# Graph network on one core: 20 of 49 blocks of typed rows made during the in-degree count

## The edit

The typed rows of node blocks 0 to 19 are made in the first program block: after every fourth or fifth histogram step of the in-degree count TensorE gets the three pieces of work of a block at once, ScalarE evicts them and stores the rows through its own queue. The count's loop on TensorE is unrolled, and waits for the node features first. The slot loop makes blocks 20 to 48 only, from its first steps on. SyncE's queue starts the edge-feature copy after the node features have landed, and the copy is written as pieces of 25 rows, alternating between the two halves of the tensor. TensorE waits for the evictions of the last early block ahead of the two small transpositions after the count. The functions that make a block's rows are moved, not changed (the removed copies are cut here).

```diff
--- before.py
+++ after.py
@@ -375,6 +375,57 @@
         def along_t(v, n):
             return v.rearrange("p (g t) -> p g t", t=TU).unsqueeze(2).to_broadcast([P, TG, n, TU])
 
+        EARLY = 20
+
+        def turned(act, b, b0):
+
+            act.wait_ge(s_xT, b + 1)
+            if b >= b0 + 2:
+                act.wait_ge(s_m, b - 1)
+            act.copy(xTs[b % 2], ps[2][:, 0:P]).then_inc(s_xTe, 1)
+
+        def relus(act, b, b0):
+
+            act.wait_ge(s_m, b + 1)
+            if b >= b0 + 2:
+                act.wait_ge(s_z, b - 1)
+            for t in range(T):
+                made = act.activation(mTs[b % 2][:, t * P:(t + 1) * P], ps[3][:, t * P:(t + 1) * P], ACT.Relu,
+                                      bias=beT[:, t:t + 1])
+            made.then_inc(s_me, 1)
+
+        def rows_out(act, b):
+
+            act.wait_ge(s_z, b + 1)
+            at_least(act, s_mst[b % MZ], 16 * (b // MZ))
+            act.copy(zrows[b % MZ][:, 0:T * D], ps[4][:, 0:T * D]).then_inc(s_ze, 1)
+            act.copy(zrows[b % MZ][:, T * D:KINDS * D].rearrange("p (k c) -> p k c", k=2),
+                     psum[:, 6 * 512:8 * 512].rearrange("p (k c) -> p k c", k=2)[:, :, 0:T * D]).then_inc(s_ze, 1)
+
+        def turn_x(pe, b, b0):
+
+            if b > b0:
+                pe.wait_ge(s_xTe, b)
+            pe.transpose(ps[2][:, 0:P], X[:, b * D:(b + 1) * D], ident).then_inc(s_xT, 1)
+
+        def messages(pe, b, b0):
+
+            pe.wait_ge(s_xTe, b + 1)
+            if b > b0:
+                pe.wait_ge(s_me, b)
+            for t in range(T):
+                made = pe.matmul(ps[3][:, t * P:(t + 1) * P], weT[:, t * D:(t + 1) * D], xTs[b % 2], start=True, stop=True)
+            made.then_inc(s_m, 1)
+
+        def typed_out(pe, b):
+
+            pe.wait_ge(s_me, b + 1)
+            at_least(pe, s_ze, 2 * b)
+            for t, to in enumerate((ps[4], ps[6], ps[7])):
+                made = pe.matmul(to[:, 0:T * D], mTs[b % 2][:, t * P:(t + 1) * P], wnT[:, (t + 1) * T * D:(t + 2) * T * D],
+                                 start=True, stop=True)
+            made.then_inc(s_z, 1)
+
         in_count = ps[5][:, 0:NB]
         out_count = ps[5][:, 64:64 + NB]
 
@@ -401,7 +452,10 @@
                 sp.dma_start(edge_fields[tail, :].rearrange("(p u) r -> p (u r)", u=U), fillf).then_inc(s_pads, 16)
                 sp.dma_start(edge_feats[tail, :].rearrange("(p u) r -> p (u r)", u=U), fille).then_inc(s_pads, 16)
                 sp.dma_start(by_place[E:BROWS, :], fillf[0:BROWS - E, 0:NF]).then_inc(s_pads, 16)
-                sp.dma_start(edge_feats[FRONT:FRONT + E, :], attr).then_inc(s_feats, 16)
+                sp.wait_ge(s_x, 32)
+                assert E % (2 * 25) == 0
+                sp.dma_start(edge_feats[FRONT:FRONT + E, :].rearrange("(a b r) f -> b a (r f)", a=2, r=25),
+                             attr.rearrange("(a b r) f -> b a (r f)", a=2, r=25)).then_inc(s_feats, 16)
                 spots = marks.rearrange("(p c) o -> p (c o)", p=P)
                 width = MARKS // P
                 for c0 in range(0, width, U * FE):
@@ -459,6 +513,16 @@
                 act.wait_ge(s_wT, T + T * (T + 1) + 2)
                 act.copy(w3ew[:, :], ps[6][0:FE, 0:D]).then_inc(s_wTe, 1)
                 act.wait_ge(s_x, 32)
+                for j in range(EARLY + 2):
+                    if j < EARLY:
+                        turned(act, j, 0)
+                    if 1 <= j < EARLY + 1:
+                        relus(act, j - 1, 0)
+                    if j >= 2:
+                        b = j - 2
+                        rows_out(act, b)
+                        act.wait_ge(s_ze, 2 * b + 2)
+                        act.dma_start(typed_msgs[b * P:(b + 1) * P, :], zrows[b % MZ]).then_inc(s_mst[b % MZ], 16)
 
             @block.tensor
             def _(pe):
@@ -477,17 +541,24 @@
                 pe.wait_ge(s_wTe, T + 4)
 
 
-                def ins(i, more=TB):
-                    for j in range(more):
-                        hist_sum(pe, in_count, i * TB + j, j % 2, opens=isinstance(i, int) and i + j == 0,
-                                 closes=isinstance(i, int) and i * TB + j == HB - 1)
-                in_steps(pe, PAIRS, ins)
-                ins(PAIRS, DST_REST)
+                pe.wait_ge(s_x, 32)
+                done = 0
+                for n in range(HB):
+                    hist_sum(pe, in_count, n, n % 2, opens=n == 0, closes=n == HB - 1)
+                    while done < (n + 1) * (EARLY + 2) // HB:
+                        if done < EARLY:
+                            turn_x(pe, done, 0)
+                        if 1 <= done < EARLY + 1:
+                            messages(pe, done - 1, 0)
+                        if done >= 2:
+                            typed_out(pe, done - 2)
+                        done += 1
 
                 pe.wait_ge(s_tot, 1)
                 pe.matmul(ps[2][:, 0:NB], before[:, :], indeg, start=True, stop=True).then_inc(s_pref, 1)
                 pe.matmul(ps[2][:, 64:64 + NB], ones[:, :], indeg, start=True, stop=True).then_inc(s_pref, 1)
                 pe.wait_ge(s_end, 1)
+                pe.wait_ge(s_ze, 2 * EARLY)
                 pe.transpose(ps[4][0:NB, 0:P], ends, ident).then_inc(s_endT, 1)
                 pe.transpose(ps[4][0:NB, P:2 * P], steps_, ident).then_inc(s_endT, 1)
                 pe.wait_ge(s_past, 1)
@@ -982,8 +1053,8 @@
                 sp.dma_start(same_row[:, 0:CHUNKS].rearrange("o (p j) -> (o p) j", j=JB), same[0:CP, :]).then_inc(s_same_st, 16)
                 sp.dma_start(same_row[:, CHUNKS:OVR], zeros[0:1, :]).then_inc(s_same_st, 16)
                 for n in range(GB):
-                    if 3 <= n < NB + 3:
-                        b = n - 3
+                    b = EARLY + n - 3
+                    if EARLY <= b < NB:
                         sp.wait_ge(s_ze, 2 * b + 2)
                         sp.dma_start(typed_msgs[b * P:(b + 1) * P, :], zrows[b % MZ]).then_inc(s_mst[b % MZ], 16)
                     if n == MARK_LOAD:
@@ -1142,77 +1213,40 @@
                     at_least(act, s_slot_st[k], 16 * (n // 2))
                     act.copy(tabs[:, k, 0:3, :], ps[k][:, 0:3 * SLOTS].rearrange("p (r g) -> p r g", r=3)).then_inc(s_slot_e, 1)
 
...
                 for n in range(GB + 1):
                     if n < GB:
                         pick(n)
                     if n >= 1:
                         store(n - 1)
-                        if n - 1 < NB:
-                            turned(n - 1)
-                    if 2 <= n < NB + 2:
-                        message(n - 2)
-                    if 3 <= n < NB + 3:
-                        rows(n - 3)
+                    b = EARLY + n
+                    if EARLY <= b - 1 < NB:
+                        turned(act, b - 1, EARLY)
+                    if EARLY <= b - 2 < NB:
+                        relus(act, b - 2, EARLY)
+                    if EARLY <= b - 3 < NB:
+                        rows_out(act, b - 3)
 
             @block.tensor
             def _(pe):
                 def outs(j0, j1):
                     for j in range(j0, j1):
                         hist_sum(pe, out_count, HB + j, (HB + j) % 2, opens=j == 0, closes=j == HB - 1)
...
                 outs(0, AHEAD)
                 for n in range(GB):
                     k = n % 2
-                    if n < NB:
-                        turn(n)
+                    b = EARLY + n
+                    if b < NB:
+                        turn_x(pe, b, EARLY)
                     pe.wait_ge(s_sb_st, n + 1)
                     pe.wait_ge(s_slw_st, n + 1)
                     at_least(pe, s_slot_w, n - 1)
                     for r, st in enumerate((sl_st, sb_st, w_st)):
                         last = pe.transpose(ps[k][:, r * SLOTS:(r + 1) * SLOTS], st[:, k * SLOTS:(k + 1) * SLOTS], ident)
                     last.then_inc(s_slot_T, 1)
-                    if 1 <= n < NB + 1:
-                        message(n - 1)
-                    if 2 <= n < NB + 2:
-                        rows(n - 2)
+                    if EARLY <= b - 1 < NB:
+                        messages(pe, b - 1, EARLY)
+                    if EARLY <= b - 2 < NB:
+                        typed_out(pe, b - 2)
                     outs(*shares[n])
```

More of the change, by code:

```diff
@@ L1143, in store @@
                     act.copy(tabs[:, k, 0:3, :], ps[k][:, 0:3 * SLOTS].rearrange("p (r g) -> p r g", r=3)).then_inc(s_slot_e, 1)
[L1145 to L1163, removed]
                 for n in range(GB + 1):
@@ L1181, in outs @@
                         hist_sum(pe, out_count, HB + j, (HB + j) % 2, opens=j == 0, closes=j == HB - 1)
[L1182 to L1199, removed]
                 outs(0, AHEAD)
```

## What the kernel has to compute

```python
def _L0_gnn_ref(node_feature, W_e, b_e, W_n, b_n, edge_src, edge_dst, edge_type, node_type):
    src = node_feature[edge_src]
    parts = [jax.nn.relu(node_feature)]
    for t in range(n_types):
        msg = jax.nn.relu(src @ W_e[t].T + b_e[t])
        msg = jnp.where((edge_type == t)[:, None], msg, jnp.zeros((), msg.dtype))
        parts.append(jax.ops.segment_sum(msg, edge_dst, num_segments=N))
    agg = jnp.concatenate(parts, axis=1)
    updated = jnp.zeros((N, out_dim), node_feature.dtype)
    for t in range(n_types):
        o = agg @ W_n[t].T + b_n[t]
        updated = jnp.where((node_type == t)[:, None], o, updated)
    return updated + node_feature
...
x = _layernorm(x + _L0_gnn_ref(x, ..., src, dst, edge_type_3, node_type_3), axis=-1)
x = _layernorm(x + _L1_gnn_ref(x, ..., edge_index, edge_weight), axis=-1)
x = _layernorm(x + _L2_gnn_ref(edge_index, x), axis=-1)
x = _layernorm(x + _L3_gnn_ref(x, edge_attr_64, src, dst, 6250, ...), axis=-1)
```

## Baseline

| | before |
|---|---|
| time, median of 3 runs | 5077.31 us (5074.22 to 5079.03) |
| profiled execution | 5080.29 us |
| its span | 5078.5 us |
| TensorE busy | 3739.1 us (74%) |
| VectorE busy | 3254.1 us (64%) |
| ScalarE busy | 1314.2 us (26%) |
| GpSimd busy | 1974.3 us (39%) |
| edge-feature copy, issue to landing | 162.0 us |
| mean granted clock of TensorE | 0.929 |

### One profiled run, no edit

One profiled execution on the slowest core, in us unless ns is written; L12 is line 12 of the kernel. 1 busy time (PEld: TensorE's weight loads), 2 busy tenths in 40 slices (PEclk: granted clock), 3 DMA queues, 4 the chain that ended last, 5 costly groups with the idle time before them and its releaser, 6 DMA issues. The chain is left out here.

```text
span 5078.5 us, 99492 instructions
## 1 busy us (share of the span) xinstructions
PE 3739.1 (74%) x38930; PEld 2731.3 (54%) x38930; DVE 3254.1 (64%) x4529; ACT 1314.2 (26%) x3164; POOL 1974.3 (39%) x2050
## 2 busy tenths in 40 slices
PE   4457855555555555545888886499998699989997
PEld 3345655555555555545777775255555244444444
DVE  7886898888988898875777766666666500230022
ACT  0015666555565556640000002200001100010000
POOL 0051277777777777745777773000000003000300
PEclk9998898988888899887999998799999799989998
DMA  9646889999999999997788875488885467656664
GB/s 310 222 109 213 284 297 335 339 341 342 344 337 336 335 344 345 338 248 237 227 228 232 229 227 126 180 304 308 302 306 204 152 203 226 198 165 203 212 191 140
DMA packets 710810, 1297.27 MB, mean 255 GB/s; under 512 B 367384, under 2 KB 512428, under 8 KB 701260
## 3 DMA queue, kind: packets, MB, share of 16 engines
q1 hardware_dynamic: 579516, 823.86, 49.9%
q10 hardware_dynamic: 60300, 314.88, 16.2%
q0 software_dynamic: 70576, 152.66, 11.7%
HBM read 814.90 MB, written 529.03 MB: 265 GB/s over the span
## 5 line engine op out<-in xcount | busy, mean ns | idle before, releaser
L1460 PE MATMUL psum<-big 128*128 128x98 bf16 x7936 | 930.2, 215 | 701.1 <-DVE big L1441 486.3
L1411 POOL DMA_INDIRECT big<-typed_msgs,big x1216 | 1147.5, 944 | 519.0 <-issue 331.2
L1460 PEld LDWEIGHTS psum<-big 128*128 128x128 bf16 x7936 | 791.5, 100 | 752.9 <-DVE big L1441 521.5
L2111 PE MATMUL psum<-big 128*128 128x512 bf16 (+1 forms) x4704 | 992.1, 373 | 82.5 <-DMA big<-adj 82.5
L1461 PE MATMUL psum<-big 128*128 128x49 bf16 x7936 | 916.0, 197 | 1.3 <-issue 1.3
L1462 PE MATMUL psum<-big 128*128 128x49 bf16 x7936 | 911.5, 190 | 0.2 <-issue 0.2
L1462 PEld LDWEIGHTS psum<-big 128*128 128x128 bf16 x7936 | 841.1, 107 | 1.3 <-issue 1.3
L1461 PEld LDWEIGHTS psum<-big 128*128 128x128 bf16 x7936 | 796.1, 100 | 3.9 <-issue 3.9
L2111 PEld LDWEIGHTS psum<-big 128*128 128x128 bf16 x4704 | 460.3, 98 | 605.8 <-DMA big<-adj 82.9
L1696 PE MATMUL psum<-big 128*128 128x192 f32 x3648 | 649.5, 334 | 117.9 <-DMA big<-typed_msgs,big 100.0
L1921 PE MATMUL psum<-big 128*128 128x416 f32 x1984 | 655.9, 494 | 63.4 <-DVE big L1955 62.4
(11 more groups left out here) (320 smaller groups left out, 2758.1 us busy)
## 6 DMA issues: line engine op xcount, KB each, us to landing
wadj<-big ACTq DMA_DIRECT2D x248, 784.0 KB
big<-wadj SPq DMA_DIRECT2D x124, 1568.0 KB, 7.4
big<-adj SPq DMA_DIRECT2D x210, 896.0 KB, 4.8
big<-staged SPq DMA_DIRECT2D x304, 384.0 KB, 4.1
staged<-big SPq DMA_DIRECT2D x60, 1920.0 KB
adj<-big ACTq DMA_DIRECT2D x62, 1568.0 KB
big<-edge_feats SPq DMA_DIRECT2D x456, 128.0 KB, 4.3
edge_feats<-in_edge_attr SPq DMA_DIRECT2D x1, 51562.5 KB, 162.0
```

What stands on the lines that cost most here:

```text
L1411: pool.indirect_dma_start(out=sgot4[:, c, u, 0:D], out_offset=None, in_=typed_rows, in_offset=bass.IndirectOffsetOnAxis(ap=pairs4i[:, g, u ...
L1460: pe.matmul(to[:, 0:2 * NB], lo, hi_b[:, q, t, 0:2, 0:NB], start=True, stop=False)
L2111: last = pe.matmul(ps[c % 2][:, 0:len(blocks) * P], terms_[:, k, b * D:(b + 1) * D], ring_a[:, m % RA, 0:len(blocks), s * P:(s + 1) * P], ...
```

## Expected

VectorE was taken to limit the in-degree count. Burst waits of +24 us less 17 us from the slot loop gave +7 us, less a little at the start: 5083 us, range 5060 to 5106 us.

## Timing with the edit

Change in run time: +0.94%.

| | before | after |
|---|---|---|
| time, median of 6 runs each | 5076.65 us | 5124.7 us |
| lowest and highest | 5072.96, 5082.79 us | 5121.88, 5129.74 us |
| span of the profiled execution | 5078.5 us | 5124.0 us |
| mean granted clock of TensorE | 0.929 | 0.9 |
| edge-feature copy, issue to landing | 162.0 us | 182.9 us |

The ratio is 1.0094, with a 95% interval of 1.0081 to 1.0107: slower by 48 us, where 5083 us was forecast and 5106 us was the upper end.

What follows compares the result with a forecast made beforehand.

Steps and rivals of the forecast that it cites:

- What the slot loop gives back: Slot loop: 20 of 49 blocks leave it, each step falling from 3.84 to 3.0 us, saving 17 us.
- That a burst makes VectorE wait: In-degree count: VectorE can go on for 3.2 us but gets its next one-hot buffer after 4.4 us.
- How long a burst is: TensorE in the in-degree count: issuing one block of typed rows takes 2.6 us, estimated from slot-loop times.
- the lost time: In-degree count: each burst costs VectorE 1.2 us, 20 times, so 24 us, all on the path.
- The copy and the early wait for the node features: Edge-feature copy: 36 us longer, some 10 us later, ending before the count's closing work; the early wait costs nothing.
- The first loads: Kernel start: the early wait for node features may free these loads for a few microseconds.
- The other side: Bursts hide better in TensorE's gaps: 10 us lost, loop saves 17, start 5, ending at 5065 us; faster had chance 0.26.

## Afterwards

### Why the prediction was wrong

**The main cause.** Twenty node blocks are made as bursts on TensorE between histogram steps of the in-degree count, where VectorE sets the pace and has only two one-hot buffers. VectorE waits 20 times for 59.1 us in all, the edge fields are loaded 61.6 us later, and the slot loop gives back only 18.6 us. About half of the waits come from the bursts being whole, the other half from TensorE's clock, which is low when a burst begins. With the same work cut into pieces, one after each histogram step, the waits are gone and the kernel took 5072.57 us, 0.9981 times before; as TensorE's clock is high there too, that alone doesn't part the two causes. With the bursts left whole and the clock held up by a product that nothing reads, put in after each histogram step that no burst follows, the waits fell to 27.6 us and the kernel took 5097.4 us, 1.0029 times before, which does.

**What the slot loop gives back: right.** 17 us were forecast, from steps of 3.84 us with a block and 3.0 us without. The stretch became 18.6 us shorter, with the same two step times.

**That a burst makes VectorE wait: right as a mechanism.** The forecast had VectorE run 3.2 us ahead and get its next buffer after the burst and the histogram step behind it. The trace shows this, burst by burst.

**How long a burst is: the step that failed.** A block was taken for 2.6 us, derived from the slot loop, and the lost time for 1.2 us a burst, 24 us in all. The lost time measured 2.95 us a burst, 59.1 us in all. From the start of its transposition to the end of its products a burst lasted 3.9 to 5.5 us, 4.6 us on average, and 2.9 us where the filler held the clock up. The 2.6 us are near the truth only there, where TensorE runs at 2.4 GHz: a wait was then 1.45 us, 27.6 us in all, near the forecast. In the count most bursts begin at 1.2 GHz. The transposition takes 0.45 us (0.31 us in the slot loop), the six passes of the messages 1.49 us (0.83 us), and the six of the products up to 3.98 us (2.10 us). The price of an instruction was carried from a stretch in which TensorE is busy without a break into one in which it works for 0.95 us of every 1.6 us.

**The clock record before was misleading.** The forecast doesn't speak of the clock. It carried a price from one stretch to another, and the trace before gives a granted clock of 1.00 for both. Durations in the same trace contradict that figure. Right behind the first 44 histogram steps of the out-degree count, where 1.00 is recorded, a transposition and the messages of a block take as long as they do at 1.2 GHz; ten microseconds later, with TensorE busy for 9.6 of 10 us, they take what they take at 2.4 GHz. The stretch (1.00 is its last number but two) and the instructions (start us, us):

```profile
355.00:360.00 5.00, 3.36 (x42) 2.38 (x39) 4.78 (x12) 0.30 (x1) 4.08 (x4) 1.00 0.04 2
```

```profile
358.31 0.45 PE L1184 MATMUL psum<-wide_ident,X 128*128 128x128 f32 x1
...
361.31 1.49 PE L1190 MATMUL psum<-big,weT 128*128 128x128 f32 x6
...
368.31 0.31 PE L1184 MATMUL psum<-wide_ident,X 128*128 128x128 f32 x1
...
368.78 0.83 PE L1190 MATMUL psum<-big,weT 128*128 128x128 f32 x6
```

The same holds some 27 us behind the in-degree count. The group of the f32 passes of 228 columns there reads, before the change (busy us, mean ns of one):

```profile
L496 PE MATMUL psum<-big,ones 49*128 49x228 f32 x4 | 2.2, 664 | 0.8 <-DVEq L628 0.8
```

and after it, where the clock is recorded as 0.50:

```profile
L567 PE MATMUL psum<-big,ones 49*128 49x228 f32 x4 | 2.2, 664 | 0.8 <-DVEq L699 0.8
```

They are equal, and at 664 ns slower than a pass of 384 columns at the higher clock, which takes 486 ns. So the 1.00 of the earlier trace can't be the clock of those moments; no value other than 1.00 stands there before some 410 us. The histogram's own matmuls couldn't show it, as they take the same time at either level. Eighteen more executions of the kernel before point the same way: nine have a mean granted clock of 0.93 and nine of 0.90, at the same times (5077 to 5091 and 5078 to 5086 us). A difference of 0.033 over 5078 us is what some 335 us at 0.50 instead of 1.00 make, an estimate, and about what lies between the first matmuls at 20 us and the slot loop at 357 us. The record differs, and the kernel's time doesn't. For the in-degree count of the kernel before this is an inference, as it holds no instruction that tells the levels apart. The Trainium skill, "TensorE: Matmul & The Clock Gate", section "Seeing it yourself", warns that the trace's clock events have been seen to be unreliable on trn2; by that rule, the trace agrees. The same page of the Trainium skill, section "What's actually happening", says that the array's clock is gated by how busy it has been lately: the trace agrees, with 0.50 in histogram steps alone (TensorE busy for 59% of the time) and 1.00 where that added product filled the gaps (92%).

**The copy and the early wait for the node features: right in cost, not in its sizes.** They were to cost nothing on the path, and they cost nothing that shows. The copy was to start some 10 us later, take 36 us more and still end before the count's closing work. It started 0.9 us later, took 20.9 us more (182.9 instead of 162.0 us) and landed at 219 us, before that work only because the bursts had put it off to some 267 us. With the pieces spread out the count kept its old length, until some 206 us, and the copy landed at 232 us, behind its end; that cost nothing either. The first loads were to gain a few microseconds and gained nothing: the count started 0.9 us later. What the forecast left out is what the new form prevents: with the copy put back as it was, in packets of about 60 KB, ScalarE waited up to 25.9 us for its stores to land, and the kernel took 5195.52 us, 1.0224 times before.

**The other side and the chances.** The way to a faster kernel, bursts that hide in the gaps, is what the kernel with the pieces spread out shows; the changed kernel doesn't hide them. Slower had been given a chance of 0.35, and the upper end of 5106 us was missed by 19 us, since no term of the sum allowed for a slower TensorE.

**What stays open.** Of the 61.6 us, 59.1 us are the waits and 0.9 us the later start. The other 1.6 us are an estimate: without a wait VectorE starts an instruction 0.48 us after one of 0.56 us began, an overlap of 0.08 us, which each of the 20 waits takes away. The new form of the copy and its wait for the node features weren't run one without the other; as the copy was issued at 36.09 us, at once behind the instruction ahead of it, the wait can't have held it up. How the one-piece copy holds up the stores, and why the stages behind the slot loop took 11.6 us more in the profiled execution of the kernel with the pieces spread out, isn't shown.

### What to carry to other kernels

Work moved into another engine's gaps has to be cut to the size of a gap, not only to its sum: with two buffers, what is longer than the slack of two steps (here 3.2 us less 0.85 and 0.95 us, so 1.4 us) comes back as a wait of the engine that sets the pace. Price it at the clock of the place where it goes, by durations of clock-bound instructions there and not by the clock row alone; a stretch of small, spaced matmuls can run at the lower clock without looking slow. And where stores share the DMA engines with one large copy, try the copy in small pieces: here that was worth some 68 us.

### What the runs showed of the hardware that I had not expected

- Sixteen bf16 matmuls of 49 columns took 0.96 us at a granted clock of 0.50 and of 1.00, while f32 passes of 384 columns were 0.64 us apart at the lower and 0.32 us at the higher level.
- More work made TensorE's bursts shorter: a filler product after each histogram step that no burst follows, 0.57 us of busy time, kept the clock at 1.00 from about 60 us on and took 31.5 us off VectorE's waits.
- A DRAM-to-DRAM copy written as one piece went out in packets of about 60 KB. Beside it the 590 KB stores of another queue landed 26.3 to 28.6 us apart, the slowest 53.6 us after its issue; beside pieces of 6.4 KB a store took 9.4 us from issue to landing, as a median. The one-piece copy itself landed 13 us sooner (169.8 against 182.9 us), but with 6 stores issued beside it instead of 14: the other 8 are 4.7 MB, some 13 us at 350 GB/s by an estimate, so that neither form is shown to be the faster one.
- A trace can record a clock of 1.00 where durations show 1.2 GHz: a transposition of 0.45 us and messages of 1.49 us at a recorded 1.00, against 0.31 and 0.83 us ten microseconds later.
